# Attention and expert layer on eight cores: the query spreads of all units but the first, written into zeroed blocks by DMAs of 16-byte runs instead of by matmuls

## The chip, the cores and the metric

The kernel runs on the 8 NeuronCores of one Trainium2 chip. Each core works on 4 of the 32 batch rows and shares nothing with the others. The metric is the device time in microseconds of the slowest core, from one launch of the whole layer.

## The reference, cut to what matters

```
x: [32, 256, 128], H = 16 heads of width 8, clip distance R = 64
q, k, v = layernorm(x) @ W_qkv + b_qkv ;  q = q / sqrt(8)
dist  = clip(j - i, -64, 64) + 64
score = q . k  +  q[b, h, i, :] . rel_emb_k[dist[i, j], :]      # second term: this change
attn  = softmax(score)
ctx   = attn . v + attn . rel_emb_v[dist]
x     = x + ctx @ W_out + b_out
x     = x + sum over top-2 of 8 experts of  w_e * (silu(n @ w0_e) * (n @ w1_e)) @ wo_e,   n = layernorm(x)
```

## The kernel before, in words

A core's four batch rows are cut into 8 **units** (`NU`): a unit is one batch row and 8 of its 16 heads, in two groups `g2` of four heads. A unit has 8 **slots** of 32 query positions, so attention is 64 slots. Slots 28 to 83 also hold the expert matmuls of batch rows that are done, one half expert per slot at first, two at the end. PE, ACT, DVE and POOL each run a program written out slot by slot; waits on semaphores tie them together. Inside a slot the small steps are placed by half slots (`hs` is twice the slot's number, or one more), from the tables `PRE`, `FIRST` and `POST`.

In a slot `s`, PE writes the scores of its 32 positions: `scores` has two matmuls for q.k (L513) and sixteen small ones (L522) that add the relative term. These use `a1` as weights: for each octet of positions a block of 64 rows by 32 columns (8 places `q` times 4 heads), in which row `8q + d` holds element `d` of the query at place `q` and all else is zero, against shifted copies `ek` of the embedding. DVE takes the row maxima (L961), ACT the exponentials into `prob` (L808). PE then transposes `prob` (L534) one slot later and `prel`, the band near the diagonal, five slots later (L547). `prel` comes through DRAM on the SP queue: `store_p(s)` writes `prob` to `pscr` once ACT has finished the slot (L299), and `load_prel` at every even slot reads the two slots before it back, skewed, in four DMAs (L309), after the stores have landed. SP's program is in order too.

`a1` has two buffers, one for units of each parity. **A spread** makes half of a unit's `a1`: PE multiplies the constant `sel8` by the high and low part of the projected queries (L481, L482: four matmuls of 256 columns) into the bank `LX`, which copies each query to the rows of all 8 places, and DVE multiplies by the 0/1 mask `oct8` into `a1` (L905). Two spreads make a unit; the first unit's two run before slot 0 on other banks, the other 14 at the half slots `SPREAD0` to `SPREAD3`. All small steps share the bank `LX`: `lx_free` makes PE wait until the last result in it has been taken. The first slot of a unit waits for the unit's spreads:

```
                if n == 0:
                    pe.wait_ge(s_stk[2 * half], b + 1)
                    pe.wait_ge(s_stk[2 * half + 1], b + 1)
                    pe.wait_ge(s_a1, 2 * (u + 1))
```

Of the kernel before, what the change touches and what calls it, by code (L numbers as in the profile page):

```python
# [48 lines left out]
       "STACK1": -8, "SPREAD0": -6, "SPREAD1": -4, "STACK2": -2, "STACK3": 0, "SPREAD2": 8, "SPREAD3": 10}  # L49
FIRST = {("SUMS", 1): 1, ("NORM", 1): 6, ("ROWS_T", 1): 14, ("PROJECT", 1): 16, ("HI", 1): 18, ("LO", 1): 20,  # L50
         ("VALUES", 1): 19, ("STACK0", 1): 22, ("VALUES", 0): 2, ("STACK2", 0): 0, ("STACK3", 0): 4}
POST = {"CX0": -6, "CX1": 2, "CN_T": 4, "OUT_PROJ": 6, "NORM_2": 9, "XS": 10, "GATE": 12, "GE": 14, "GATE_SUM": 15, "WEIGHTS": 16}
FAR_T, FAR_P = 6, 12
# [35 lines left out]
def layer_program(nc, x, w_qkv, small, sel_in, ek_win, pick_in, w0, w1, wo, out):  # L89
    ctx = ExitStack()  # L90
    with ctx:
# [19 lines left out]
        sel8 = sb("sel8", [P, UB, GH, NG, 8, HD], F32R)  # L111
# [24 lines left out]
        a1 = sb("a1", [P, 2, S // 8, 8, GH])  # L136
        val = sb("val", [P, 2, NC, H, VS])
# [51 lines left out]

        pscr = nc.dram_tensor("pscr", [UH, NG, P, PW], F32, kind="Internal").ap()  # L190
# [21 lines left out]
        s_oct, s_masks, s_selr, s_sel8 = sem("s_oct"), sem("s_masks"), sem("s_selr"), sem("s_sel8")  # L212
# [8 lines left out]
        s_sp_ps, s_a1, s_a2 = sem("s_sp_ps"), sem("s_a1"), sem("s_a2")  # L221
        s_a2f = [sem(f"s_a2f{i}") for i in range(NG)]
# [17 lines left out]
        def repeated(half, g2):  # L240

            heads = ident[:, R * half + GH * HD * g2:R * half + GH * HD * g2 + GH * HD]
            return heads.rearrange("p (h d) -> p h d", d=HD).unsqueeze(2).to_broadcast([P, GH, 8, HD])
# [4 lines left out]
        def after(stage_, b):  # L248
# [5 lines left out]
        SPREAD = {before(f"SPREAD{k}", b): (UB * b + k // 2, k % 2) for b in range(NB) for k in range(4)  # L254
                  if b > 0 or k > 1}
# [13 lines left out]
        def _(sp):  # L269
# [41 lines left out]

            for slot in range(SLOTS + 1):
# [12 lines left out]
        def _(gp_):  # L325
# [69 lines left out]
            for g2 in range(NG):  # L395
                gp_.tensor_copy(sel8[:, 1, :, g2, :, :], repeated(1, g2)).then_inc(s_sel8, 1)
# [36 lines left out]
        def _(pe):  # L433
# [38 lines left out]
            def spread(u, k, o=LX):  # L472

                b, half = divmod(u, UB)
                pe.wait_ge(s_hi, b + 1)
                pe.wait_ge(s_lo, b + 1)
                if u == 1:
                    pe.wait_ge(s_sel8, NG)
# [249 lines left out]
        def _(act):  # L728
# [29 lines left out]
            def st_pre(hs):  # L758
                if hs in HI:
                    hi_parts(HI[hs])  # L760
                if hs in ROWS_T:
                    take_xnT(ROWS_T[hs])
# [433 lines left out]
```

## Time and profile before

| | |
|---|---|
| median of 3 runs | 272.17 us (272.17 to 272.42) |
| the profiled execution | 272.51 us, of which the slowest core's span is 270.7 us |
| span of the 8 cores | 268.0 to 270.7 us |
| PE / DVE / ACT / POOL busy | 92% / 65% / 53% / 33% of the span |
| DMA | 42,473 packets, 23.40 MB, nearly all on SP's queue |

The profile is of one execution on its slowest core, core 2. Times are us from the span's start. PE is the matmuls, PEld their weight loads, SPq the DMA issues of SP's program; L numbers are lines of the kernel. A busy PE is not PE at its peak, since neighbouring matmuls overlap. PEclk is the share of TensorE's full clock that was granted.

### The profile page before, as it was taken

Reading aid. Unit: us, or ns where it says so; the run is one execution under the profiler, and the core shown is the slowest. Engines: PE = TensorE matmul, PEld = TensorE weight load, DVE = VectorE, ACT = ScalarE, POOL = GpSimd, SP = SyncE. Lnnn points to the kernel's source line nnn. Section 1 sums busy time; section 2 is a strip of 40 time slices with the busy share of each in tenths; the row PEclk is TensorE's granted clock in tenths of the full one; section 3 lists DMA queues with packets and bytes.
Section 4 is the critical chain, followed back from the end, with each engine's and each line's share of the span. In section 5 each row is a group of like instructions: output and inputs, shape, how many; then the busy total and the mean of one; then the engine's idle time right before and its main releaser. Section 6 shows DMA issues by size and latency. Waiting matters only on the chain.

```text
span 270.7 us, 8901 instructions; the slowest of 8 cores (268.0 to 270.7 us)
## 1 busy us (share of the span) xinstructions
PE 247.8 (92%) x3470; PEld 209.1 (77%) x3470; DVE 176.2 (65%) x422; ACT 142.3 (53%) x321; POOL 89.0 (33%) x159
## 2 busy tenths in 40 slices
PE   6759979998898898999999999999999999888993
PEld 2337657786677687888998898888988889877993
DVE  4977754575576679447674686365657555379883
ACT  1135654746456475756575757575757572322220
POOL 4506999698022344702123154311111210010000
PEclk9765888999999999999999999999999999999999
DMA  6993543543455454434353444444444442000000
GB/s 120 268 281 107 114 102 74 116 118 71 101 107 118 87 105 80 75 71 91 63 91 59 88 91 96 75 90 90 73 76 88 92 92 41 2 0 4 19 2 19
DMA packets 42473, 23.40 MB, mean 86 GB/s; under 512 B 8512, under 2 KB 41664, under 8 KB 42432
## 3 DMA queue, kind: packets, MB, share of 16 engines
q1 hardware_dynamic: 42432, 22.84, 39.8%
q8 instruction: 28, 0.46, 0.8%
q14 instruction: 13, 0.11, 0.3%
HBM read 13.19 MB, written 9.63 MB: 84 GB/s over the span
## 4 chain that ended last, share of the span: by engine, by line
PE 68%; DMA 11%; DVE 10%; SPq 4%; issue 4%; ACT 2%; DVEq 0%; ACTq 0%
PE o_b L612 11%; PE pt_b L534 7%; PE s_b L522 6%; DMA pscr<-prob 6%; PE h_b L598 5%; PE rt_b L571 5%; PE s_b L513 4%; DMA prel<-pscr 4%; PE h_b L600 4%; PE h_b L599 4%; PE rt_b L547 4%; SPq L309 4%; PE rt_b L574 2%; DVE nmax L961 2%; PE lx_b L465 2%
## 5 line engine op out<-in xcount | busy, mean ns | idle before, releaser
L961 DVE TENSOR_REDUCE nmax<-s_b 128x2 f32<-128x512 f32 x50 | 34.5, 689 | 41.7 <-PE s_b L522 41.6
L808 ACT ACTIVATE prob<-s_b,nmax 128x256 f32<-128x256 f32 x100 | 42.0, 471 | 35.5 <-DVE nmax L961 35.5
L375 POOL TENSOR_TENSOR pm<-pT,tri 128x256 f32<-128x256 f32 x32 | 23.4, 732 | 91.6 <-ACT pT L816 89.7
L816 ACT ACTIVATE pT<-pt_b 128x512 f32<-128x512 f32 x64 | 38.3, 599 | 12.6 <-PE pt_b L534 11.2
L534 PE MATMUL pt_b<-small_sb,prob 128*128 128x128 f32 x256 | 39.8, 280 | 0.0
L612 PE MATMUL o_b<-wo_sb,ffn 128*128 128x128 f32 x256 | 34.2, 276 | 3.5 <-DVE resid L1053 3.4
L361 POOL TENSOR_TENSOR a<-qk,head 128x256 fp32r<-128x256 f32 x56 | 32.6, 614 | 10.1 <-ACT qk L748 10.1
L612 PEld LDWEIGHTS o_b<-wo_sb,ffn 128*128 128x128 f32 x256 | 31.2, 191 | 4.5 <-DVE ffn L1042 3.7
L598 PE MATMUL h_b<-xw_hi,w_hi 128*128 128x256 f32 x100 | 31.8, 318 | 0.0
L534 PEld LDWEIGHTS pt_b<-small_sb,prob 128*128 128x128 f32 x256 | 31.1, 146 | 0.4 <-issue 0.2
L547 PE MATMUL rt_b<-small_sb,prel 128*128 128x128 f32 x128 | 25.2, 279 | 4.2 <-DMA prel<-pscr 3.5
L824 ACT ACTIVATE rT<-rt_b 128x256 f32<-128x256 f32 x41 | 15.7, 384 | 25.2 <-PE rt_b L547 25.2
L513 PE MATMUL s_b<-qk,a 128*128 128x256 f32 x100 | 24.8, 330 | 3.8 <-DVE qk L955 3.4
L600 PE MATMUL h_b<-xw_hi,w_lo 128*128 128x256 f32 x100 | 28.2, 282 | 0.0
L599 PE MATMUL h_b<-xw_lo,w_hi 128*128 128x256 f32 x100 | 28.0, 280 | 0.0
L522 PE MATMUL s_b<-ek,a 64*32 64x72 f32 (+15 forms) x800 | 23.3, 291 | 0.0
L571 PE MATMUL rt_b<-pT,val 128*32 128x128 f32 x512 | 20.4, 275 | 1.8 <-issue 1.0
L839 ACT ACTIVATE ffn<-h_b 128x512 f32<-128x512 f32 x25 | 15.0, 601 | 11.2 <-PE h_b L600 11.2
L547 PEld LDWEIGHTS rt_b<-small_sb,prel 128*128 128x128 f32 x128 | 15.4, 142 | 6.7 <-issue 5.6
L598 PEld LDWEIGHTS h_b<-xw_hi,w_hi 128*128 128x128 f32 x100 | 18.8, 188 | 2.2 <-issue 0.7
L1036 DVE SCALAR_TENSOR_TENSOR ffn<-ffn,h_b 128x512 f32<-128x512 f32 x25 | 17.0, 681 | 5.2 <-ACT ffn L839 5.2
L1053 DVE SCALAR_TENSOR_TENSOR resid<-o_b,wf,resid 128x128 f32<-128x128 f32 x64 | 19.3, 343 | 1.3 <-PE o_b L612 1.3
(157 smaller groups left out, 489.6 us busy)
## 6 DMA issues: line engine op xcount, KB each, us to landing
prel<-pscr SPq DMA_DIRECT2D x128, 64.0 KB, 2.9
pscr<-prob SPq DMA_DIRECT2D x32, 160.0 KB, 3.0
pscr<-prob SPq DMA_DIRECT2D x16, 128.0 KB, 3.1
pscr<-prob SPq DMA_DIRECT2D x16, 96.0 KB, 3.1
prob<-w SPq DMA_DIRECT2D x1, 1024.0 KB, 11.1
ffn<-w SPq DMA_DIRECT2D x1, 1024.0 KB, 13.5
resid<-x SPq DMA_DIRECT2D x4, 128.0 KB, 5.9
out<-resid SPq DMA_DIRECT2D x4, 128.0 KB, 2.5
```

The costliest lines, as they stand in the source:

```text
L513: mm(o[:, g2, 0:S], a2[:, u % 2, g2, QS * n:QS * n + QS, :].rearrange("p q h -> p (q h)"), qk[:, b % 2, 2 * half + g2, 1, :], start=True, ...
L522: last = mm(o[32 * i:32 * i + 32, g2, k0:k0 + width], a1[rows, u % 2, oct_, :, :].rearrange("p q h -> p (q h)"), ek[rows, c, j0:j0 + width ...
L534: last = tr(PT[:, S * g2 + P * kc:S * g2 + P * kc + P], prob[:, v % 2, n, g2, P * kc:P * kc + P], ident)
L547: last = tr(RT[:, P * g2:P * g2 + P], prel[:, n, g2, :], ident)
L571: mm(o_of(g2, m), val[:, b % 2, kc, UH * half + GH * g2 + m, :], pT[:, k, :, g2, kc, m, :], start=(kc == 0), stop=False)
L598: mm(o_m, w01_hi[:, i, e, cols], xw_hi[:, b % 2, :], start=True, stop=False)
L599: mm(o_m, w01_hi[:, i, e, cols], xw_lo[:, b % 2, :], start=False, stop=False)
L600: last = mm(o_m, w01_lo[:, i, e, cols], xw_hi[:, b % 2, :], start=False, stop=True)
L612: last = mm(OB[:, D * c:D * c + D], act_of[j % RING][:, S * m + P * c:S * m + P * c + P], wo_sb[:, e, m, :], start=(m == 0), stop=(m == NM ...
L808: f(prob[:, u % 2, n, g2, :], logits(slot)[:, g2, 0:S], ACT.Exp, bias=nmax[:, slot % 2, g2:g2 + 1], scale=1.0).then_inc(s_exp, 1)
L816: f(pT[:, hu % 2, hp, :, :, :, :].rearrange("p x c h q -> p (x c) h q"), PT[:, :].rearrange("p (a q h) -> p a h q", a=NG * NC, h=GH), ACT. ...
L961: V.tensor_reduce(nmax[:, slot % 2, :], logits(slot)[:, :, 0:S], AX.X, ALU.max, negate=True).then_inc(s_mx, 1)
```

## The change

The 14 spreads of units 1 to 7 are gone, with their 56 matmuls, the 14 masked copies of DVE, and half of `sel8`. In their place, for each batch row, a new step `QROWS` transposes the projected queries back to position rows on PE (two 128x128 transposes into `LX`), ACT copies them to `qrow` with the elements reordered so that the four heads of a group lie side by side, and SP stores `qrow` to a DRAM buffer `qd` (`store_queries`, one DMA for a batch row). Then `load_queries` writes them into `a1`: for each unit, group and place one DMA of 8 partitions by 32 octets by 4 floats, so 256 runs of 16 bytes; 16 DMAs for a unit, 112 in all. They write only the places that are not zero; POOL zeroes the second buffer of `a1` once with a memset, and the first unit's spreads leave zeros in the other one. For unit `u` they are issued four at a time, behind the store and loads of slots 3, 4, 5 and 6 of unit `u - 1`.

```diff
 PRE = {"SUMS": -38, "NORM": -34, "ROWS_T": -30, "PROJECT": -26, "HI": -24, "LO": -22, "STACK0": -14, "VALUES": -13,
-       "STACK1": -8, "SPREAD0": -6, "SPREAD1": -4, "STACK2": -2, "STACK3": 0, "SPREAD2": 8, "SPREAD3": 10}
+       "STACK1": -8, "STACK2": -2, "STACK3": 0, "QROWS": -24}
+A1_SLOT = 3
...
+        def scr_queries(u, g2, place):
+            b, half = divmod(u, UB)
+            return bass.AP(qd.tensor, (b % 2) * S * D + place * D + (NG * half + g2) * GH * HD,
+                           [[GH, HD], [8 * D, S // 8], [1, GH]])
...
+            def store_queries(b):
+                sp.wait_ge(s_qr, b + 1)
+                if b >= 3:
+                    sp.wait_ge(s_a1d[0], 256 * (b - 2))
+                if b >= 2:
+                    sp.wait_ge(s_a1d[1], 256 * (b - 1))
+                sp.dma_start(qd[b % 2].rearrange("(c p) d -> p c d", p=P),
+                             qrow[:, :].rearrange("p (c d) -> p c d", c=NC)).then_inc(s_qst, 16)
+
+            def load_queries(u, g2, places):
+
+                if u >= 2:
+                    sp.wait_ge(s_s, UH * (u - 1))
+                sp.wait_ge(s_qst, 16 * (u // UB + 1))
+                sp.wait_ge(s_a1z, 1)
+                for q in places:
+                    rows = slice(R * g2 + HD * q, R * g2 + HD * q + HD)
+                    sp.dma_start(a1[rows, u % 2, :, q, :], scr_queries(u, g2, q)).then_inc(s_a1d[u % 2], 16)
+
             for slot in range(SLOTS + 1):
                 if slot < UH * NU:
                     store_p(slot)
                 t = slot - 1
                 if 0 <= t < UH * NU and t % 2 == 1:
                     load_prel(t // UH, t % UH - 1)
+                for hs in (2 * slot - 2, 2 * slot - 1):
+                    if hs in QROWS:
+                        store_queries(QROWS[hs])
+                u, k = slot // UH + 1, slot % UH - A1_SLOT
+                if u < NU and 0 <= k < 4:
+                    load_queries(u, k // 2, range(4 * (k % 2), 4 * (k % 2) + 4))
...
-            for g2 in range(NG):
-                gp_.tensor_copy(sel8[:, 1, :, g2, :, :], repeated(1, g2)).then_inc(s_sel8, 1)
+            gp_.memset(a1[:, 1, :, :, :], 0.0).then_inc(s_a1z, 1)
...
+            def query_rows(b):
+                pe.wait_ge(s_qk32, b * 2 + 2)
+                for c in range(NC):
+                    last = tr(LX[:, D * c:D * c + D], qk32[:, 0, P * c:P * c + P], ident)
+                last.then_inc(s_qr_ps, 1)
+                lx_taken.append((s_qr, b + 1))
...
-                    pe.wait_ge(s_a1, 2 * (u + 1))
+                    if u == 0:
+                        pe.wait_ge(s_a1, 2)
+                    else:
+                        pe.wait_ge(s_a1d[u % 2], 256 * ((u + 1) // 2))
...
-                if hs in SPREAD:
+                if hs in QROWS:
                     lx_free()
-                    spread(*SPREAD[hs])
+                    query_rows(QROWS[hs])
...
+            def take_queries(b):
+                act.wait_ge(s_qr_ps, b + 1)
+                if b >= 1:
+                    act.wait_ge(s_qst, 16 * b)
+                f(qrow[:, :].rearrange("p (y d h) -> p y h d", d=HD, h=GH),
+                  LX[:, 0:NC * D].rearrange("p (y h d) -> p y h d", d=HD, h=GH), ACT.Copy).then_inc(s_qr, 1)
...
-                if hs in SPREAD:
-                    take_spread(*SPREAD[hs])
```

On SP's queue, in slots 12 to 14 (the second unit's last half; `prel<-pscr` is `load_prel`, `pscr<-prob` is `store_p`, and what stands in brackets is what the row waits for). Before:

```order
L299 DMA pscr<-prob 128x2x160 [waits s_pr2,s_exp]
L309 DMA prel<-pscr 32x4x128 [waits s_rt_ps,s_pw1]
L309 DMA prel<-pscr 32x4x128 x3
L299 DMA pscr<-prob 128x2x160 [waits s_pr2,s_exp]
L299 DMA pscr<-prob 128x2x128 [waits s_pr3,s_exp]
L309 DMA prel<-pscr 32x4x128 [waits s_rt_ps,s_pw2]
L309 DMA prel<-pscr 32x4x128 x3
L299 DMA pscr<-prob 128x2x96 [waits s_pr3,s_exp]
```

and in the changed kernel, from slot 12's `load_prel` to slot 14's loads of queries (`a<-qd`):

```order
L320 DMA prel<-pscr 32x4x128 [waits s_rt_ps,s_pw1]
L320 DMA prel<-pscr 32x4x128 x3
L340 DMA a<-qd 8x32x4 [waits s_a1z,s_qst,s_s]
L340 DMA a<-qd 8x32x4 x3
L310 DMA pscr<-prob 128x2x160 [waits s_pr2,s_exp]
L340 DMA a<-qd 8x32x4 [waits s_a1z,s_qst,s_s]
L340 DMA a<-qd 8x32x4 x3
L310 DMA pscr<-prob 128x2x128 [waits s_pr3,s_exp]
L320 DMA prel<-pscr 32x4x128 [waits s_rt_ps,s_pw2]
L320 DMA prel<-pscr 32x4x128 x3
L340 DMA a<-qd 8x32x4 [waits s_a1z,s_qst,s_s]
L340 DMA a<-qd 8x32x4 x3
```

Eight loads of queries stand between slot 12's `load_prel` and slot 14's store, and four more behind slot 14's `load_prel`.

On PE, at the start of the third unit (slot 16): the band transposes and transposes of slot 15, then the scores with the unit's waits. Before:

```order
L547 MATMUL rt_b<-small_sb,prel 128x128 [waits s_pr1,s_cT,s_rt]
L547 MATMUL rt_b<-small_sb,prel 128x128
L534 MATMUL pt_b<-small_sb,prob 128x128 [waits s_pt,s_exp]
L534 MATMUL pt_b<-small_sb,prob 128x128 x3
L513 MATMUL s_b<-qk,a 128x256 [waits s_a2,s_a1,s_exp,s_stk1,s_stk0]
L513 MATMUL s_b<-qk,a 128x256
L522 MATMUL s_b<-ek,a 32x72 x2
L522 MATMUL s_b<-ek,a 32x80 x2
```

and in the changed kernel:

```order
L587 MATMUL rt_b<-small_sb,prel 128x128 [waits s_pr1,s_cT,s_rt]
L587 MATMUL rt_b<-small_sb,prel 128x128
L574 MATMUL pt_b<-small_sb,prob 128x128 [waits s_pt,s_exp]
L574 MATMUL pt_b<-small_sb,prob 128x128 x3
L553 MATMUL s_b<-qk,a 128x256 [waits s_a2,s_a1d0,s_exp,s_stk1,s_stk0]
L553 MATMUL s_b<-qk,a 128x256
L562 MATMUL s_b<-ek,a 32x72 x2
L562 MATMUL s_b<-ek,a 32x80 x2
```

The matmuls are the same; the scores' first matmul now waits for the DMAs' semaphore `s_a1d0` in the place of `s_a1`, DVE's.

On PE, behind the scores of slot 0: the stack matmuls of `STACK2` (`lx_b<-qk_hi,sel`), the scores of slot 1 (`h_b<-qk,a` and `h_b<-ek,a`), and the values matmul. Before:

```order
L465 MATMUL lx_b<-qk_hi,sel 128x256 [waits s_lo,s_hi,s_xnT]
L466 MATMUL lx_b<-qk_lo,sel 128x256
L465 MATMUL lx_b<-qk_hi,sel 128x256
L466 MATMUL lx_b<-qk_lo,sel 128x256
L513 MATMUL h_b<-qk,a 128x256 x2
L522 MATMUL h_b<-ek,a 32x104 x2
L522 MATMUL h_b<-ek,a 32x112 x2
L522 MATMUL h_b<-ek,a 32x120 x2
L522 MATMUL h_b<-ek,a 32x128 x2
L489 MATMUL lx_b<-wqkv_sb,xnT 128x128 [waits s_stk2]
L489 MATMUL lx_b<-wqkv_sb,xnT 128x128
L534 MATMUL pt_b<-small_sb,prob 128x128 [waits s_exp]
```

and in the changed kernel:

```order
L500 MATMUL lx_b<-qk_hi,sel 128x256 [waits s_lo,s_hi,s_xnT]
L501 MATMUL lx_b<-qk_lo,sel 128x256
L500 MATMUL lx_b<-qk_hi,sel 128x256
L501 MATMUL lx_b<-qk_lo,sel 128x256
L520 MATMUL lx_b<-small_sb,qk 128x128 [waits s_qk32,s_stk2]
L520 MATMUL lx_b<-small_sb,qk 128x128
L553 MATMUL h_b<-qk,a 128x256 x2
L562 MATMUL h_b<-ek,a 32x104 x2
L562 MATMUL h_b<-ek,a 32x112 x2
L562 MATMUL h_b<-ek,a 32x120 x2
L562 MATMUL h_b<-ek,a 32x128 x2
L526 MATMUL lx_b<-wqkv_sb,xnT 128x128 [waits s_qr]
```

The two transposes of the query rows now stand ahead of slot 1's scores, with a wait for ACT's copy of the stack (`s_stk2`), and the values wait for ACT's copy of the query rows (`s_qr`).

## Rows read from the trace of the kernel before

**Rows 1.** The page, part 1: busy us (share of the span) xinstructions.

```profile
PE 247.8 (92%) x3470; PEld 209.1 (77%) x3470; DVE 176.2 (65%) x422; ACT 142.3 (53%) x321; POOL 89.0 (33%) x159
```

**Rows 2.** Busy us (x instructions) by engine and stretch; clock, DMA share, GB/s.

```profile
40.00:60.00 20.00, 19.13 (x323) 15.38 (x324) 12.81 (x27) 11.10 (x24) 17.17 (x30) 0.93 0.46 102
60.00:80.00 20.00, 17.77 (x322) 13.88 (x320) 12.51 (x25) 11.48 (x25) 8.36 (x14) 1.00 0.45 96
160.00:180.00 20.00, 20.00 (x291) 17.68 (x289) 11.49 (x23) 13.54 (x31) 6.12 (x10) 1.00 0.41 78
```

**Rows 3.** Tile lx_b: ns (least/median/most) of the spread's masked copy.

```profile
L905 DVE TENSOR_TENSOR a<-lx_b,oct x14: 1056/1100/1132, 30.9 to 186.0; 128x512 f32<-128x512 f32 x14
```

**Rows 4.** Timeline of weight loads, around one spread in the full stretch.

```profile
180.84 0.19 PEld L481 LDWEIGHTS lx_b<-qk_hi,sel 128*128 128x128 f32 x1 [0.27 <-issue]
...
181.31 0.19 PEld L598 LDWEIGHTS h_b<-xw_hi,w_hi 128*128 128x128 f32 x1
...
182.04 0.24 PEld L547 LDWEIGHTS rt_b<-small_sb,prel 128*128 128x128 f32 x2
...
182.25 0.47 PEld L534 LDWEIGHTS pt_b<-small_sb,prob 128*128 128x128 f32 x4
```

**Rows 5.** DMA: queue (packets, MB, share), issue ns, and us to landing.

```profile
q1 hardware_dynamic: 42432, 22.84, 39.8%
...
L309 SPq DMA_DIRECT2D prel<-pscr x128: 320/431/3404, 27.3 to 225.4; - x128
...
DMA to landing us min/median/max: 1.9/2.9/5.1
...
L299 SPq DMA_DIRECT2D pscr<-prob x64: 359/377/1712, 20.8 to 219.8; - x64
```

**Rows 6.** Timeline around the start of the last unit: ACT, SP, PE.

```profile
189.64 0.84 ACT L808 ACTIVATE prob<-s_b,nmax 128x256 f32<-128x256 f32 x2 [0.81 <-DVE nmax L961]
...
179.44 3.60 SPq L299 DMA_DIRECT2D pscr<-prob  x2
...
190.97 1.86 SPq L309 DMA_DIRECT2D prel<-pscr  x4
...
193.70 0.48 PE L513 MATMUL s_b<-qk,a 128*128 128x256 f32 x2
```

**Rows 7.** Timeline around the start of the third unit: SP, then ACT and PE.

```profile
51.95 1.82 SPq L299 DMA_DIRECT2D pscr<-prob  x2
55.53 1.74 SPq L309 DMA_DIRECT2D prel<-pscr  x4
57.37 2.40 SPq L299 DMA_DIRECT2D pscr<-prob  x2
60.30 4.72 SPq L309 DMA_DIRECT2D prel<-pscr  x4
...
58.52 0.84 ACT L808 ACTIVATE prob<-s_b,nmax 128x256 f32<-128x256 f32 x2 [0.95 <-DVE nmax L961]
...
60.93 0.48 PE L513 MATMUL s_b<-qk,a 128*128 128x256 f32 x2
```

**Rows 8.** PE's gaps and the granted clock behind them; cores 2, 7.

```profile
38.32 0.41 PE L547 MATMUL rt_b<-small_sb,prel 128*128 128x128 f32 x2 [1.97 <-DMA prel<-pscr]
...
39.00:42.00 3.00, 3.00 (x26) 0.53 0.38 72
...
58.23 0.41 PE L547 MATMUL rt_b<-small_sb,prel 128*128 128x128 f32 x2 [1.32 <-DMA prel<-pscr]
...
59.00:62.00 3.00, 3.00 (x27) 0.50 0.47 72
62.00:65.00 3.00, 3.00 (x47) 0.50 0.35 89
```

**Rows 9.** Timeline of the first slot: ACT, PE.

```profile
20.66 0.60 ACT L748 ACTIVATE qk<-lx_b 128x512 fp32r<-128x512 f32 x1
...
20.24 0.80 PE L513 MATMUL h_b<-qk,a 128*128 128x256 f32 x2
```

More of the change, by code:

```diff
@@ L110, in layer_program @@
         sel = sb("sel", [P, 4, P], F32R)
-        sel8 = sb("sel8", [P, UB, GH, NG, 8, HD], F32R)
+        sel8 = sb("sel8", [P, GH, NG, 8, HD], F32R)
         oct16, oct8 = sb("oct16", [P, 16]), sb("oct8", [P, 8])
@@ L136, in layer_program @@
         a1 = sb("a1", [P, 2, S // 8, 8, GH])
+        qrow = sb("qrow", [P, NC * D])
         val = sb("val", [P, 2, NC, H, VS])
@@ L221, in layer_program @@
         s_sp_ps, s_a1, s_a2 = sem("s_sp_ps"), sem("s_a1"), sem("s_a2")
+        s_qr_ps, s_qr, s_qst, s_a1z = (sem(n) for n in ("s_qr_ps", "s_qr", "s_qst", "s_a1z"))
+        s_a1d = [sem(f"s_a1d{i}") for i in range(2)]
         s_a2f = [sem(f"s_a2f{i}") for i in range(NG)]
@@ L238, in layer_program, with repeated @@
             "s_h0", "s_h1", "s_th", "s_ag", "s_ug", "s_wo", "s_acc", "s_out"))
-        def repeated(half, g2):
-            heads = ident[:, R * half + GH * HD * g2:R * half + GH * HD * g2 + GH * HD]
+        def repeated(g2):
+            heads = ident[:, GH * HD * g2:GH * HD * g2 + GH * HD]
             return heads.rearrange("p (h d) -> p h d", d=HD).unsqueeze(2).to_broadcast([P, GH, 8, HD])
@@ L253, in layer_program @@
         STACK = {before(f"STACK{g}", b): (b, g) for b in range(NB) for g in range(4) if b > 0 or g > 1}
-        SPREAD = {before(f"SPREAD{k}", b): (UB * b + k // 2, k % 2) for b in range(NB) for k in range(4)
-                  if b > 0 or k > 1}
+        QROWS = {before("QROWS", b): b for b in range(NB)}
         VALUES = {before("VALUES", b): b for b in range(NB)}
@@ L470, in stack, with spread @@
                     lx_taken.append((s_stk[g], b + 1))
[L472 to L478, printed above, removed]
+            def spread(k, o):
+                pe.wait_ge(s_hi, 1)
+                pe.wait_ge(s_lo, 1)
                 for i in range(2):
-                    w = sel8[:, half, 2 * k + i, :, :, :].rearrange("p x q d -> p (x q d)")
-                    mm(o[:, S * i:S * i + S], w, qk_hi[:, b % 2, 0, :], start=True, stop=False)
-                    last = mm(o[:, S * i:S * i + S], w, qk_lo[:, b % 2, 0, :], start=False, stop=True)
+                    w = sel8[:, 2 * k + i, :, :, :].rearrange("p x q d -> p (x q d)")
+                    mm(o[:, S * i:S * i + S], w, qk_hi[:, 0, 0, :], start=True, stop=False)
+                    last = mm(o[:, S * i:S * i + S], w, qk_lo[:, 0, 0, :], start=False, stop=True)
                 last.then_inc(s_sp_ps, 1)
-                if o is LX:
-                    lx_taken.append((s_a1, 2 * u + k + 1))
+            def query_rows(b):
[4 more added lines that the diff above has]
+                lx_taken.append((s_qr, b + 1))
             def values(b):
@@ L629, in _ @@
             stack(0, 1, RT)
-            spread(0, 0, OB)
-            spread(0, 1, HP[:, 0, :])
+            spread(0, OB)
+            spread(1, HP[:, 0, :])
             def st_pre(hs):
@@ L762, in st_pre @@
                     take_xnT(ROWS_T[hs])
+                if hs in QROWS:
+                    take_queries(QROWS[hs])
                 if hs in STACK:
@@ L887, in take_qk @@
                     dve.wait_ge(s_hi, b)
+                    dve.wait_ge(s_qr_ps, b)
                 V.tensor_scalar(qk32[:, 0, :], o[:, 0:S], bqk_sb[:, 0:1], float(HD) ** -0.5,
@@ L940, in _ @@
             for g2 in range(NG):
-                V.tensor_copy(sel8[:, 0, :, g2, :, :], repeated(0, g2)).then_inc(s_selr, 1)
+                V.tensor_copy(sel8[:, :, g2, :, :], repeated(g2)).then_inc(s_selr, 1)
             dve.wait_ge(s_masks, 2)
@@ L949, in _ @@
             shifted_keys(0, range(3, 8))
-            take_spread(0, 0, OB)
+            take_spread(0, OB)
             dve.wait_ge(s_stk_ps, 2)
```

19 lines of the change are left out of this document (9 added, 10 removed).

## The prediction

> **What bounds the kernel now.** I read the page's busy line first, then the busy time by stretch, then the timeline at the starts of units, where the change puts its new wait. PE is busy for 92% of the span, DVE for 65% [rows 1]. By stretch, PE's idle time is 0.9 us between 40 and 60 us, 2.2 us between 60 and 80, and none between 160 and 180 [rows 2]. So PE's program, in its order, is the bound, and nothing that PE does can move into a hole: whatever holds PE up at one row holds up everything behind it. The DMA queue is not a bound (0.41 to 0.46 of the 16 engines' time), but its latency is long against a slot: a load of `prel` lands 2.9 us after its issue in the median, 1.9 at the least and 5.1 at the most, and one issue takes SP 0.43 us [rows 5], 0.47 from one to the next (four in 1.86 us) [rows 6].
>
> **What the change takes away.** In the full stretch the first weight load of a spread is at 180.84 and that of the next matmul behind it at 181.31 [rows 4]: a spread costs PE 0.47 us, and 14 are gone, 6.6 us. DVE loses 14 masked copies of 1.10 us [rows 3], 15.4 us. DVE is at 65%, so I count nothing for it beyond PE's share; if every copy stood on the path, another 8.8 us would come back. Two transposes cost PE 0.21 us (from 182.04 to 182.25, [rows 4]); the query rows need four pairs, 0.8 us. ACT's four copies of 256 columns take less than the 0.60 us of one of 512 [rows 9] and ACT is half idle; POOL's memset is needed only by slot 3. Both cost nothing, or 2.4 us if all of ACT's stood on the path.
>
> In slot 0 the query rows stand ahead of slot 1's scores and need the bank that ACT empties until 21.26 (20.66 + 0.60), while the scores began at 20.24 [rows 9]. That is 1.0 us, and the transposes, at the low clock there, 0.4 more; some of it goes into waits that slot 1 had anyway. I take +1.
>
> **What it adds: the last loads of a unit come too late.** The scores of a unit's first slot wait for all 16 loads, and the last four are issued behind slot 6's store and its four loads of `prel`. I follow the last unit [rows 6]. ACT ends slot 54 at 190.48 (189.64 + 0.84). The store and four loads of `prel` keep SP until 192.83. The four loads of queries then go at 192.9, 193.35, 193.8 and 194.3, and the last lands 2.9 us later, at 197.2. PE stood ready for the scores at 193.70: it waits 3.5 us. The rest of slot 55, which it had done by then, was all that it could do meanwhile. Four units begin in the full stretch: 14.0 us.
>
> Earlier the slots are shorter and SP itself falls behind. For the third unit [rows 7]: slot 12's `prel` is issued by 57.27, then four query loads to 59.15. Slot 13's store, at 57.37 before, goes at 59.2 and lands at 62.1; only then may slot 14's `prel` go (60.30 before), until 64.0. The last query load goes at 65.4 and lands at 68.3, against scores at 60.93: 7.3 us. I take this for the starts of the second and fourth units too: 21.9 us. While PE waits, the chain through DRAM catches up, so the 3.1 us of idle time of [rows 2] go into these waits: -3.
>
> **How long such a load takes.** No row shows runs of 16 bytes. A packet took 41 ns on average (39.8% of 16 engines' 270.7 us over 42,432 packets) at a mean of 538 bytes [rows 5]. By bytes alone 16 would cost 1 ns, so a load of 256 runs drains in between 0.02 and 0.65 us if it is spread over 16 engines. I take the upper end, since no row shows that a packet's time shrinks with its bytes. Against 0.47 us per issue, four loads end 0.7 us later than issue alone says; seven times, +4.9.
>
> The Trainium skill (DMA: Bandwidth & Descriptors, on why a DMA increments its semaphore by 16) says that a DMA issued from SP runs on the largest number of engines, up to 16, that divides the slowest dimension of both sides, and here that dimension is 8. No row of this trace shows a transfer with 8 partitions. By it a load would drain in up to 1.3 us instead of 0.65, and the seven waits would grow as in the second rival.
>
> **The clock.** A gap of 1.97 us of PE is followed by three microseconds at 0.53 of the clock, and on core 7 one of 1.32 us by six at 0.50 [rows 8]: 1.2 GHz instead of 2.4, which costs 1.4 to 3 us of a full PE. Each of the seven waits is longer than these gaps. I take 2.0 us each, +14; the bounds are 1.0 (PE not full behind the wait) and 3.4.
>
> **Sum**, against the profiled execution's 272.5 us: waits 14.0 + 21.9 - 3.0 = 32.9, drain 4.9, clock 14.0, start 1.0, query rows 0.8, spreads -6.6: +47.0, so 319.5. That execution was 0.3 us over the median of the runs shown, so 319 us.
>
> **Rivals.** *Short waits, still slower.* The loads are issued in 0.36 us and land after 1.9 us, the least of [rows 5]. Then the late waits are 2.1 us and the early ones 5.9, less the 3: 23.1; with the clock at 1.0 each, 7.0, no drain, and the other terms, -4.8: 298 us. For it: such small transfers carry little. Against it: the least of 128 landings would have to be the rule.
>
> *The 16-byte runs set the pace.* If a run costs an engine 41 ns and only 8 engines serve a load, one takes 1.3 us and 16 take 21. With half of a unit's stores and `prel` loads (4,096 packets by 41 ns over 16 engines, halved: 5.2 us) the queue needs 26 us from slot 3's store to the last load, and 2.4 more to land. The third unit has 9.0 us there (51.95 to 60.93, [rows 7]), the last 14.3 (179.44 to 193.70, [rows 6]). The waits become 19.6 and 14.3 us, 116 in all in the place of 40.8 with the drain, and the time about 395 us. It decides once a load takes more than its issue, 0.47 us, which on 8 engines is 15 ns for each run; half way, at 28 ns, it is about 350. Against it: the queue is less than half used, and 41 ns includes half a kilobyte of data.
>
> *The wait is hidden, and the kernel faster.* The last load lands within the 3.2 us between ACT's end of slot 54 and the scores [rows 6]. Then only 6.6 - 0.8 - 1.0 = 4.8 us count: 267 us. SP needs 2.35 us for the store and `prel` and 1.9 for the four loads before any has landed, so this fails even with a landing after no time; it needs SP to reach slot 6's work early, or an issue of 0.1 us.
>
> *Nothing measurable*: the waits would have to equal 4.8 us over seven units, 0.7 each; no row points there.
>
> **How the numbers follow.** The forecast, waits with clock loss at 305 to 335 us, 0.60; the pace of the 16-byte pieces 0.18; the short waits 0.17; hidden 0.04; nothing 0.01. The likeliest gives 319. Eight in ten reach from the short waits' 297 to a third of the way into the second rival, 360. All but the last two are slower: slower 0.95, within 0.2% (what a measurement of this kernel can tell from no change) 0.01, faster 0.04.
>
> **What the profile after would show.** In the list of waits, PE's scores (`s_b<-qk,a`, and `h_b` never, since units start on even slots) held by the DMA `a<-qd` seven times, 3 to 5 us late in the kernel and 6 to 9 early, about 38 us in all; PEclk at 0.5 behind each; SP issuing 112 DMAs of 4 KB at 0.4 to 0.5 us each, landing after about 3. Landings that grow within a burst of four, and loads of `prel` that come late for the band transposes, would mean the second rival; a landing near 2 us the short waits. A spread's 0.47 us is right if PE's instructions between two starts of units are shorter by 0.9 us. The forecast is wrong if SP's issue of these loads takes much more or less than 0.47 us, for it counts four times in every wait, or if the clock stays up through a wait of 3.5 us.

## The result: slower by a fifth, and the profile after

The changed kernel takes 331.11 us (median of 4 runs, 328.98 to 331.58), the kernel before 272.3 (272.17 to 272.91): 1.216 times as long, 95% interval 1.2128 to 1.2193, or 59 us more. 319 was predicted, with a range of 297 to 360.

From the page of the changed kernel, parts 1 to 3 and 6 (the rows of before are [rows 1, 5]):

```profile
PE 264.2 (80%) x3422; PEld 218.9 (66%) x3422; DVE 165.6 (50%) x408; ACT 145.0 (44%) x325; POOL 88.6 (27%) x158
...
PEclk9998966995599659985999699978998999999998
...
q1 hardware_dynamic: 73088, 23.82, 33.4%
...
prel<-pscr SPq DMA_DIRECT2D x128, 64.0 KB, 2.2
```

PE runs 48 matmuls fewer than before and is busy 16.4 us longer: the engine did not get more work, its clock fell. The rest of the time it stands still. DVE has the 14 copies fewer that were foreseen. The queue has 30,656 packets more and a smaller share of its engines' time.

Waits of PE, longest first (engine, what it waited with, for whom: us in total, times, longest us):

```profile
PE s_b L553 <- issue: 40.6, 7, 9.7
PE rt_b L587 <- DMA prel<-pscr: 4.6, 3, 3.6
PE o_b L652 <- DVE resid L1101: 3.4, 4, 1.1
PE s_b L553 <- DVE qk L1003: 2.6, 1, 2.6
```

L553 is the scores' first matmul (L513 before). Seven times, once at each start of a unit behind the first, it is held for a time for which the view names nobody: the query loads' landings are not matched with their issues in this trace (the page gives them no time to landing), so their wait reads as "issue". That the loads are what it waits for follows from the order in time, below. The seven are 9.68, 7.52, 9.13, 5.10, 3.73, 2.46 and 2.99 us, 40.6 together; averaged over the eight cores 23.8 us for the three early starts and 13.2 for the four late ones, 37.0.

The start of the last unit: SP's issues, ACT's exponentials and PE around them (start, duration, engine and line).

```profile
243.93 0.84 ACT L857 ACTIVATE prob<-s_b,nmax 128x256 f32<-128x256 f32 x2 [0.81 <-DVE nmax L1009]
...
244.79 0.38 SPq L310 DMA_DIRECT2D pscr<-prob  x1
245.27 1.83 SPq L320 DMA_DIRECT2D prel<-pscr  x4
247.22 1.97 SPq L340 DMA_DIRECT2D a<-qd  x4
249.28 0.41 SPq L310 DMA_DIRECT2D pscr<-prob  x1
...
247.64 0.60 PE L574 MATMUL pt_b<-small_sb,prob 128*128 128x128 f32 x4
251.24 0.47 PE L553 MATMUL s_b<-qk,a 128*128 128x256 f32 x2 [2.99 <-issue]
```

This is the chain that [rows 6] foretold. ACT is done with slot 54 at 244.77, the store goes at once, then the four loads of `prel`, then the four of queries, the last at 248.70 (each is 0.49 us behind the one before). In the trace's events the last of them lands at 251.03, 2.3 us later, and the scores start 0.2 us behind it. PE had been ready since 248.25.

The start of the third unit, SP's queue and PE:

```profile
68.47 1.87 SPq L340 DMA_DIRECT2D a<-qd  x4
70.44 0.41 SPq L310 DMA_DIRECT2D pscr<-prob  x1
70.95 1.85 SPq L320 DMA_DIRECT2D prel<-pscr  x4
72.90 1.97 SPq L340 DMA_DIRECT2D a<-qd  x4
74.97 0.41 SPq L310 DMA_DIRECT2D pscr<-prob  x1
75.50 2.04 SPq L340 DMA_DIRECT2D a<-qd  x4
77.64 0.41 SPq L310 DMA_DIRECT2D pscr<-prob  x1
78.15 1.83 SPq L320 DMA_DIRECT2D prel<-pscr  x4
80.09 1.97 SPq L340 DMA_DIRECT2D a<-qd  x4
82.16 0.41 SPq L310 DMA_DIRECT2D pscr<-prob  x1
...
75.08 0.66 PE L587 MATMUL rt_b<-small_sb,prel 128*128 128x128 f32 x2 [3.65 <-DMA prel<-pscr]
...
84.11 0.77 PE L553 MATMUL s_b<-qk,a 128*128 128x256 f32 x2 [7.52 <-issue]
```

From 68.47 to 82.6 SP issues one DMA after the other, with no pause longer than 0.12 us. The loads of `prel` at 70.95 stand behind four query loads, and PE waits 3.65 us for them; the last four query loads are issued by 82.06, and PE stands for another 7.52 us. In [rows 7] SP had pauses of 1.8 us (behind 53.77) and 0.5 us (behind 59.77), and another between the two stores that share the row at 57.37. SP's time for issuing, not the data, is what the early slots have run out of.

Stretches of the changed kernel (length, busy time of PE, PEld, DVE, ACT and POOL with counts, then clock, DMA share, GB/s), to be read beside [rows 2]:

```profile
75.00:92.00 17.00, 9.40 (x116) 7.47 (x116) 2.23 (x4) 3.36 (x7) 3.86 (x7) 0.50 0.35 70
...
200.00:240.00 40.00, 37.13 (x549) 31.73 (x549) 20.60 (x51) 23.26 (x54) 11.32 (x18) 0.91 0.40 80
```

Around the wait of 7.52 us (76.6 to 84.1) the granted clock is 0.50, 1.2 GHz in the place of 2.4, for all of the 17 us: it falls at 75, at the end of the wait for `prel`, and is back at 92, eight microseconds behind the start of the scores. Late it falls too, behind each wait of 2.5 to 5 us: from 218 to 225 us it is 0.52.

The issue of one load (ns, least/median/most), on core 5 and on core 2, and that of a load of `prel` on core 5:

```profile
L340 SPq DMA_DIRECT2D a<-qd x112: 263/482/1477, 32.8 to 248.7; - x112
...
L340 SPq DMA_DIRECT2D a<-qd x112: 264/357/1233, 30.0 to 229.2; - x112
...
L320 SPq DMA_DIRECT2D prel<-pscr x128: 308/424/1617, 30.4 to 282.1; - x128
```

The median is 357 or 358 ns on each of the cores 0, 2, 4 and 6, and 482 on each of 1, 3, 5 and 7; from one issue of a group to the next it is 0.40 and 0.52 us. The former end after 310 to 319 us, the latter after 324 to 330, and the latter set the time.

### The profile page after: what moved, and what is told of

Its sections match the earlier page's. It is cut to its first block, busy times and chain, and to the rows that moved or that the text cites. A ratio compares the mean times of both kernels' runs of the same rounds, so it can differ in the third digit from the quotient of the medians.

```text
span 329.8 us, 8922 instructions; the slowest of 8 cores (310.4 to 329.8 us)
## 1 busy us (share of the span) xinstructions
PE 264.2 (80%) x3422; PEld 218.9 (66%) x3422; DVE 165.6 (50%) x408; ACT 145.0 (44%) x325; POOL 88.6 (27%) x158
## 3 DMA queue, kind: packets, MB, share of 16 engines
q1 hardware_dynamic: 73088, 23.82, 33.4%
## 4 chain that ended last, share of the span: by engine, by line
PE 67%; issue 16%; DVE 8%; ACT 3%; DMA 3%; SPq 1%; DVEq 0%; ACTq 0%
PE o_b L652 9%; PE pt_b L574 8%; PE s_b L562 6%; PE s_b L553 6%; PE rt_b L611 5%; PE h_b L638 5%; PE rt_b L587 4%; PE h_b L640 3%; PE h_b L639 3%; DVE nmax L1009 2%; PE rt_b L614 2%; ACT prob L857 2%; PE lx_b L500 2%; DMA prel<-pscr 2%; PE h_b L562 1%
## 5 line engine op out<-in xcount | busy, mean ns | idle before, releaser
L553 PE MATMUL s_b<-qk,a 128*128 128x256 f32 x100 | 28.0, 367 | 44.1 <-issue 40.6
L411 POOL TENSOR_TENSOR pm<-pT,tri 128x256 f32<-128x256 f32 x32 | 23.8, 744 | 108.1 <-ACT pT L865 108.1
L553 PEld LDWEIGHTS s_b<-qk,a 128*128 128x128 f32 x100 | 17.9, 224 | 47.8 <-issue 45.1
L574 PE MATMUL pt_b<-small_sb,prob 128*128 128x128 f32 x256 | 43.5, 298 | 0.4 <-ACT pT L865 0.3
L397 POOL TENSOR_TENSOR a<-qk,head 128x256 fp32r<-128x256 f32 x56 | 32.9, 619 | 33.1 <-ACT qk L788 33.1
L574 PEld LDWEIGHTS pt_b<-small_sb,prob 128*128 128x128 f32 x256 | 33.9, 156 | 1.9 <-issue 1.7
L638 PE MATMUL h_b<-xw_hi,w_hi 128*128 128x256 f32 x100 | 33.8, 338 | 0.8 <-DVE ffn L1084 0.8
L587 PE MATMUL rt_b<-small_sb,prel 128*128 128x128 f32 x128 | 27.0, 295 | 6.3 <-DMA prel<-pscr 4.6
L639 PE MATMUL h_b<-xw_lo,w_hi 128*128 128x256 f32 x100 | 29.2, 292 | 0.0
L562 PE MATMUL s_b<-ek,a 64*32 64x72 f32 (+15 forms) x800 | 25.3, 313 | 0.0
L611 PE MATMUL rt_b<-pT,val 128*32 128x128 f32 x512 | 22.4, 296 | 1.4 <-issue 1.1
L639 PEld LDWEIGHTS h_b<-xw_lo,w_hi 128*128 128x128 f32 x100 | 20.1, 201 | 0.0
```

The costliest lines, as they stand in the source:

```text
L553: mm(o[:, g2, 0:S], a2[:, u % 2, g2, QS * n:QS * n + QS, :].rearrange("p q h -> p (q h)"), qk[:, b % 2, 2 * half + g2, 1, :], start=True, ...
L562: last = mm(o[32 * i:32 * i + 32, g2, k0:k0 + width], a1[rows, u % 2, oct_, :, :].rearrange("p q h -> p (q h)"), ek[rows, c, j0:j0 + width ...
L574: last = tr(PT[:, S * g2 + P * kc:S * g2 + P * kc + P], prob[:, v % 2, n, g2, P * kc:P * kc + P], ident)
L587: last = tr(RT[:, P * g2:P * g2 + P], prel[:, n, g2, :], ident)
L611: mm(o_of(g2, m), val[:, b % 2, kc, UH * half + GH * g2 + m, :], pT[:, k, :, g2, kc, m, :], start=(kc == 0), stop=False)
L638: mm(o_m, w01_hi[:, i, e, cols], xw_hi[:, b % 2, :], start=True, stop=False)
```

## The experiments

Each ratio is to the kernel before, run on the same chip. "Gaps" are PE's waits in front of the scores at the seven starts, the mean over the eight cores.

**Earlier loads.** The late waits should vanish if only the loads of slot 6 were late.

```
-A1_SLOT = 3
+A1_SLOT = 2
```

> The 16 loads of a unit are issued one slot earlier (behind slots 2 to 5 instead of 3 to 6); nothing else changes, the same packets go through the same queue. Theory A (the last four loads are issued too late, behind the store and the loads of prel of slot 6): the last burst now stands behind slot 5, where there are no loads of prel, so in the late units it lands before PE is at the scores and the four late waits (2.2 to 5.1 us in the changed kernel) go to nearly nothing, with the clock loss behind them; the early ones shrink by about 3 to 4 us each. Time about 285 us, between 275 and 300. Theory B (the 16-byte runs keep the queue busy and set the pace): the loads end a fixed time after they begin, so one slot earlier takes at most one slot, 2 to 3 us, from each wait and little of the clock loss: 310 to 320 us.

Measured: 304.34 us, 1.121 (1.1161 to 1.1259). The gaps at the four late starts fell from 13.2 to 1.4 us, and between the starts of slots 32 and 63 the time is that of before within half a microsecond for each eight slots. The three early ones fell from 23.8 to 9.8 only, and the clock still drops there:

```profile
40.00:60.00 20.00, 12.13 (x175) 9.11 (x176) 6.86 (x14) 7.08 (x15) 11.00 (x20) 0.83 0.38 74
150.00:200.00 50.00, 49.10 (x772) 42.85 (x771) 29.51 (x73) 33.05 (x77) 16.47 (x26) 1.00 0.43 88
```

So in the full stretch one slot of distance is enough, as the theory of the late loads has it; the result between the two expectations comes from the early units, in which SP has no room at either place.

**Half the runs.** The relative term of half the queries is left out, and each load has 128 runs of 16 bytes.

```
-                           [[GH, HD], [8 * D, S // 8], [1, GH]])
+                           [[GH, HD], [8 * D, S // 16], [1, GH]])
...
-                    sp.dma_start(a1[rows, u % 2, :, q, :], ...
+                    sp.dma_start(a1[rows, u % 2, 0:S // 16, q, :], ...
```

> Each of the 112 loads moves 128 runs of 16 bytes instead of 256: only the first 16 of 32 octets are loaded, so the relative term of the other half of the queries is left out in units 1 to 7. The number of issues and their places stay. Theory A (issues and their latency): time within 3 us of the changed kernel's 331. Theory B (runs set the pace): half of the packets' time goes, the waits at unit starts fall from 41 us in all to about 25, and with the clock the time falls by 20 us or more.

Measured: 323.28 us, 1.1899 (1.1846 to 1.1952); by the two ratios, 1.1899 and 1.216, that is 7 us less than the changed kernel, more than the 3 of theory A and far from the 20 of theory B. From one issue to the next it is 0.36 us on even cores and 0.485 on odd ones, 0.04 less than in the changed kernel, and the landing comes after 1.9 us in the place of 2.3; the gaps are 32.7 in the place of 37.0. Half the runs take away an eighth of the waits, nearly what four shorter issues and one earlier landing make seven times (3.9 us). If the runs set the pace, as in the second rival, the waits would have fallen by far more.

**No loads at all.** The 112 loads and PE's wait for them are left out, so the relative term of the later units is missing from the scores; the query rows and their stores stay, the spreads are gone.

```
-                for q in places:
-                    rows = slice(R * g2 + HD * q, R * g2 + HD * q + HD)
-                    sp.dma_start(a1[rows, u % 2, :, q, :], scr_queries(u, g2, q)).then_inc(s_a1d[u % 2], 16)
...
-                        pe.wait_ge(s_a1d[u % 2], 256 * ((u + 1) // 2))
+                        pe.wait_ge(s_a1z, 1)
```

> The 112 loads are left out, with PE's wait for them, so units 1 to 7 have no right relative term; the transposes of the query rows, ACT's copy and the store to DRAM stay. It prices what the change takes away and the query rows by themselves. By my sum (spreads -6.6, query rows +0.8, start +1.0) it runs in 267.5 us, 4.8 under the kernel before. If DVE's 14 masked copies stood on the path too, it is up to 8.8 us less, 259; if PE's spreads were hidden, it is 272 or more.

Measured: 273.36 us, 1.0055 (1.0018 to 1.0092). That is a miss: about 1.5 us over the kernel before, where 4.8 under it was expected. The spreads are gone, nothing waits for a load, and the kernel is still no faster than before. From the page of this run:

```profile
PE 245.4 (91%) x3422; PEld 205.5 (76%) x3422; DVE 164.6 (61%) x408; ACT 144.7 (53%) x325; POOL 88.6 (33%) x158
```

PE is busy for 2.4 us less than in [rows 1], but the span is 270.6 and was 270.7. By the median core, the scores of slot 0 begin 1.5 us later than before and those of slot 1 3.0 us. From slot 1 to slot 24, in which six of the 14 spreads stood, the time falls by 3.1 us; from slot 24 to slot 63, in which the other eight stood, by 1.5 us, in the place of the 3.8 of eight spreads. So by the traces the start loses 3.0 us and the rest wins 4.7. The runs' 1.5 us over before do not agree with that, and one trace of each kernel is not enough to settle 3 us: the median core of the kernel before ends at 269.9 us in its trace, and at 267.3 in its runs on the chip of this experiment. By the runs, with 3.0 us lost at the start, the rest wins 1.5.

The page's shares for the queue give a price for the small packets too: 35.7% of 270.6 us and 16 engines here, 33.4% of 329.8 in the changed kernel, 217 us of engines' time for 29,568 packets (28,672 of 16 bytes, and 896 of 4 bytes, eight for each load), 7.3 ns each; the trace's own records of the 16-byte packets give 8.2. That is how long one packet keeps an engine, and not how long a load is on its way. By the packets' start times in the changed kernel (core 5, medians of 28 groups), four loads begin to move 1.15 us behind the first issue and keep moving for 2.42 us, and the four issues are spread over 1.52: the packets of one load are spread over about 0.9 us, an estimate from the difference, and more than its issue takes. With half the runs it is about 0.5 (1.94 against 1.43).

**The clock, early and everywhere.** Matmuls that nobody reads fill PE's waits: ahead of the scores of the units 1 to 3 in the first kernel, and of the units 4 to 7 too in the second.

```
+                if n == 0 and 1 <= u <= 3:
+                    keep_busy((0, 24, 30, 32)[u])
```

> The changed kernel, with 24, 30 and 32 matmuls of 512 columns on zeros into the free bank o_b ahead of the scores of units 1, 2 and 3, which PE would otherwise spend waiting (5.6 to 9.7 us each). They take 0.22 us each at the full clock, 5.2 to 7 us. If the idle waits are what lowers the clock, PEclk stays near 1.0 behind these three starts and some 25 to 35 us of half clock go, worth 8 to 15 us: time 317 to 323. If the clock falls for another reason, or if the half clock costs little there since PE waits for others anyway, the time stays within 3 us of 331.

Measured: 326.8 us, 1.2043 (1.1981 to 1.2105), some 3 us under the changed kernel and less than the 8 to 15 of the expectation. On core 2 the clock of the stretch from 70 to 90 us rose from 0.74 to 1.00:

```profile
70.00:90.00 20.00, 18.98 (x305) 13.23 (x303) 7.84 (x17) 9.01 (x21) 4.79 (x9) 1.00 0.42 89
```

but the slots 0 to 16 took only 0.7 us less than in the changed kernel by the median core, and the slots 16 to 24 3.2 us less. The early slots wait for SP, and a faster PE is only earlier at the next wait. With the late starts filled as well:

```
+                if n == 0 and u >= 4:
+                    for _ in range((16, 15, 11, 12)[u - 4]):
+                        mm(o[:, 0, :], zeros[:, 0:P], zeros[:, :], start=True, stop=True)
+                    pe.wait_ge(s_a1d[u % 2], 256 * ((u + 1) // 2))
```

> The kernel with filled waits, and in addition 16, 15, 11 and 12 matmuls of 512 columns on zeros ahead of the scores of units 4 to 7, into the scores' own bank, once the exponentials before have read it; 2.4 to 3.5 us each, where PE waited 2.5 to 4.0 us in the median of the cores. If the idle waits lower the clock and the clock costs time in the full stretch, the half-clock stretches behind slots 32, 40, 48 and 56 (3.4 to 6.8 us each) go and units 4 to 7 get shorter by 1.4 to 2.7 us each beyond noise, 6 to 10 us in all: time 317 to 321. If not, it stays at the 327 of the kernel with the first three filled.

Measured: 317.95 us, 1.1744 (1.1698 to 1.179), where the clock's theory had it. In the late stage the clock is back (core 5; the changed kernel had 0.91 from 200 to 240):

```profile
190.00:230.00 40.00, 39.55 (x596) 33.19 (x596) 21.14 (x47) 24.27 (x57) 12.10 (x20) 1.00 0.40 78
```

By the two ratios, 1.2043 and 1.1744, filling the four late waits gives back 8.1 us, 2.0 for each, though the waits themselves are about as long as ever (matmuls fill them). The median core agrees: the slots 24 to 63 take 8.3 us less than with the first three waits filled. (Against the changed kernel it is 10.7, but the half clock behind slot 24 comes from the third wait, an early one.) The waits of the late stage are 13.2 us, and the clock behind them costs six tenths as much again.

**The memset later.** POOL's memset of `a1` moves behind its work for the first slot.

```
-            gp_.memset(a1[:, 1, :, :, :], 0.0).then_inc(s_a1z, 1)
...
+            gp_.memset(a1[:, 1, :, :, :], 0.0).then_inc(s_a1z, 1)
             for slot in range(SLOTS):
```

> POOL's memset of the second a1 buffer is moved from ahead of the memset of val to behind POOL's last setup copy; nothing else. In the changed kernel and in the kernel without loads, one small tensor_scalar of DVE (the first shifted key, 0.34 us before) took 2.6 us and ended with POOL's memset of val, and slot 0 began 1.5 to 1.9 us later in the median of the cores. If the memset put it there (theory M: DVE's instruction gets stuck behind POOL's two memsets, since they now stand back to back), slot 0 begins at about 17.2 us again and the time falls by 1.5 to 2 us of 331. If the start is late by chance of the DMAs' arrival, nothing changes.

Measured: 330.07 us, 1.2183 (1.2142 to 1.2223). Slot 0's scores start at 17.9 us by the median core (19.0 in the changed kernel, 17.1 before, 18.4 to 19.1 in the other kernels with the early memset), and the end does not show it: the ratio's interval holds the changed kernel's. What it cost at the start is told by DVE's row in the changed kernel, beside POOL's:

```profile
6.49 0.94 POOL L431 MEMSET a<- 128x1024 f32 x1
7.38 1.80 POOL L432 MEMSET val<- 128x2048 f32 x1
...
6.49 3.03 DVE L989 CAST sel<-small_sb 128x256 fp32r<-128x256 f32 x2
9.44 0.31 DVE L972 TENSOR_SCALAR ek<-prob,oct 128x192 f32<-128x192 f32 x1
```

In the kernel before the same two casts took 0.69 us, and it was the operation behind them that lay beside the memset of `val` for 1.93 us. A cast or `TENSOR_SCALAR` of DVE that lies beside a POOL memset ends with it, within 0.4 us in both kernels. Not every DVE operation does: on core 2 of the changed kernel the casts were through before the memsets began, and two `SCALAR_TENSOR_TENSOR` beside the memset of `val` took their usual 0.87 us. The Trainium skill (SBUF — State Buffer, on who interferes with whom) puts that down to a port that the two engines share and that one of them holds; no run here separates the port from another cause.

**The loads from POOL.** The loop of loads is moved, line for line, from SP's program into POOL's, and goes through POOL's own queue.

> The 112 loads of queries are issued from POOL's queue, at the same slots of POOL's program, instead of from SP's; the same packets. Theory A (SP's time: its issues stand behind the stores and loads of prel and behind each other): SP's program is that of before plus four stores, POOL is 27% busy and reaches slot 6 without waiting for ACT's exponentials; the seven waits (37 us in the mean of the cores) shrink to under 15 us in all and the time is 285 to 300 us. Theory B (packets): the same packets through the same engines, so 320 us or more. A third way: an issue from POOL costs much more than the 0.36 to 0.48 us from SP, then the a2 products and far masks of POOL come late, and the time is over 331.

Measured: 346.88 us, 1.2746 (1.2689 to 1.2803). Core 1's issues, and how they stand in POOL's program:

```profile
L419 POOL DMA_DIRECT2D a<-qd x112: 661/661/898, 36.6 to 263.5; - x112
...
79.89 2.32 POOL L384 TENSOR_TENSOR a<-qk,head 128x256 fp32r<-128x256 f32 x4
82.17 0.72 POOL L398 TENSOR_TENSOR pm<-pT,tri 128x256 f32<-128x256 f32 x1
82.83 2.66 POOL L419 DMA_DIRECT2D a<-qd  x4
```

An issue holds POOL for 661 ns, on every core alike, and POOL's masked copies and margins queue behind it: the gaps are 57.8 us. That is the third way of the expectation. All cores end within 339 and 345 us. So what puts the odd cores behind the even ones is the longer issue: from POOL the issue is the same on all, and so, nearly, is the end.

**The spreads of half the units only.** From the kernel before: units 1 to 3 keep their spreads, and units 4 to 7 get theirs by the loads, starting at slot 1 of the unit before; `qrow` takes the place of a zero tile, no memset.

```
-                    pe.wait_ge(s_a1, 2 * (u + 1))
+                    if u < U_DMA:
+                        pe.wait_ge(s_a1, 2 * (u + 1))
+                    else:
+                        pe.wait_ge(s_a1d[u % 2], 256 * ((u - U_DMA) // 2 + 1))
```

> From the kernel before: units 0 to 3 keep their spreads on PE and DVE; only units 4 to 7 get their a1 by the DMAs, 64 in all, issued at slots 1 to 4 of the unit before (two slots earlier than in the changed kernel), query rows and stores for batch rows 2 and 3 alone, no memset. Theory A says that the loads cost nothing once SP gets to them in time: no wait at a unit's start, and the gain is what the kernel without loads gained over before in units 4 to 7, 0.6 + 0 + 0.4 + 0.4 = 1.4 us: ratio to before 0.993 to 1.0. Theory B (the loads hold up prel and the stores on the queue): band transposes wait, ratio over 1.01.

Measured: 271.04 us, 0.9978 (0.9946 to 1.001), the same as before, in theory A's range. The gaps are 0.2 us. The loads cost nothing that can be measured where SP has room and starts early, and what the eight spreads gave back with them is no more than 0.5%.

**Earlier still.** The loads start at slot 1 of the unit before (slot 2 for the third unit).

```
-A1_SLOT = 3
+A1_SLOT = [0, 1, 2, 1, 1, 1, 1, 1]
```

> The four slots in which SP issues the loads of a unit start at slot 1 of the unit before (slot 2 for the third unit, whose query rows are stored no earlier) in the place of slot 3; all else is as changed. Theory A, SP's queue is the bound of the early units: from slot 11 to 15 of the changed kernel SP issued one DMA after the other without a pause, so an earlier place moves the same 7.9 us of issues onto the same queue, and PE waits for the loads of prel instead; little is gained over a start at slot 2 (304 us): 297 to 304. Theory B, only the place was late: the waits at the second and fourth unit vanish, 285 to 292.

Measured: 292.64 us, 1.0647 (1.0584 to 1.071). The gaps fall to 4.7 us, 2.9 of them at the third unit, whose start was moved no further than before. But the slowest core's waits show where part of them went:

```profile
PE rt_b L588 <- DMA prel<-pscr: 13.7, 5, 5.8
PE s_b L554 <- issue: 5.5, 3, 3.4
```

Both theories have their part. The time is where theory B put it (290 by the ratio), and the waits at the starts go, as the place would have it; in exchange the slowest core's PE waits 13.7 us for `prel` (4.6 on that of the changed kernel), as with a queue that is full wherever the loads stand in it.

**Two queues.** As the last, but SP issues eight loads of a unit, and ACT's program the other eight, two in each of four slots.

```
+                u = slot // UH + 1
+                k = slot % UH - A1_SLOT[u % NU]
+                if u < NU and 0 <= k < 4:
+                    load_queries(u, 1, range(2 * k, 2 * k + 2))
```

> As the run with the loads starting at slot 1, but SP issues only the eight loads of the first pair of heads (four in each of two slots), and ScalarE's program issues the other eight, two behind the exponentials of each of four slots. Theory A, SP's serial issue is the bound of the early units: 8 issues less for SP in 22 us, 3.9 us, so the waits there shrink to 1 or 2 us each and the clock stays up more: 278 to 288. Theory B, an issue costs the engine that makes it 0.36 to 0.48 us wherever it stands, and ACT is on the chain from the scores to the next spread of copies in the short slots: what SP gives back ACT loses, 295 to 304. Theory C, landings of two queues disturb each other on the eight engines: over 304.

Measured: 288.88 us, 1.052 (1.0443 to 1.0598). No start of a unit waits for its loads any more, on any core. The third unit's slots (16 to 24) take 21.7 us by the median core, against 25.2 in the run before and 22.0 in the kernel before: with four microseconds of issues off its queue, SP keeps up. Most of what is left of the loss is in the second unit, 31.1 us against 22.3:

```profile
57.93 0.43 SPq L329 DMA_DIRECT2D qd<-qrow  x1
...
61.13 0.86 ACTq L855 DMA_DIRECT2D a<-qd  x2
62.09 0.60 ACT L876 ACTIVATE pT<-pt_b 128x512 f32<-128x512 f32 x1 [6.55 <-issue]
...
62.83 1.08 PE L575 MATMUL pt_b<-small_sb,prob 128*128 128x128 f32 x4 [6.34 <-ACT pT L876]
```

ACT's first load for the third unit waits until the query rows are in DRAM, stored at 57.93 and landed before 61.13, and PE's transposes wait for the copy behind it. In this unit the order of ACT's program is in the way, and not the time of the issues; the loads of the second batch row would have to stand later in it. It was not tried, since the kernel without any loads is no faster than the kernel before (1.0055), and no order of the loads alone can be expected to win more.

## Why the prediction was right, and where its sizes were off

**What bounds the kernel**: right for the waits. Every wait of PE at a start came out in the time. It was not right for PE's work: what PE no longer does in the full stretch came out by less than half (below).

**The late waits**, 14.0 foreseen: 13.2 measured, and the chain of [rows 6] was the one seen. Inside it the landing was off: 2.3 us, and not 2.9 plus 0.7 of drain. The first run took these waits away by moving the loads one slot forward.

**The early waits**, 21.9, less 3.0: 23.8 measured, without a saving elsewhere: PE's waits for `prel` were 3.5 us before and 4.6 after. The mechanism was SP's backlog, as written, and the run with two queues shows it. The term of -3.0 failed: the chain through DRAM did not catch up during a wait, since SP, which drives it, was the one that was late.

**The drain**, +4.9: as a term of its own it is not there. A load's drain had been bounded from 0.02 to 0.65 us and the upper end taken; its packets are spread over about 0.9 us, so the drain is even longer, but it is part of the 2.3 us to landing, where the prediction set 0.7 us on top of 2.9. The half runs show what it is worth: 0.4 us of each landing for half of the packets. Waits and drain together, 37.8 foreseen and 37.0 measured (40.6 on the slowest core), agree because two misses cancel: the drain and the longer landing that are not there, and the saving of 3 us and the shorter early waits that were too hopeful. That is luck. The issues from one to the next are 0.52 us on odd cores and 0.40 on even ones, on either side of the 0.47 taken, and the gaps are 41.0 and 32.9 us. The sum is right, its split is not.

**Number of engines.** The trace's events show eight landings for each of the query loads and sixteen for each load of `prel`: eight engines serve a load whose slowest dimension is 8, as the Trainium skill has it (DMA: Bandwidth & Descriptors, on why a DMA increments its semaphore by 16). A packet keeps its engine for about 8 ns; the second rival needed 15. How much earlier a load would land on sixteen engines no run shows.

**The clock**, +14: the two runs with filled waits put it at 11.3 us at the least (331.1 of the changed kernel, against 1.1744 of 272.3, which is 319.8): 2.0 for each of the late waits, as taken, and about 1.1 for the early ones, whose half clock lay in slots that waited for SP anyway. At the most it is 18.8 us: with the same 3422 matmuls, PE is busy for 264.2 us in the changed kernel and for 245.4 without loads. Right in size.

**The start**, +1.0: 1.9 us for slot 0's scores and 1.4 more until slot 1's (from 17.90 to 20.24 before, from 18.93 to 22.69 after). The 1.4 is the wait for the bank and the transposes, as worked out from [rows 9]. The other part had not been foreseen. The memset was costed at nothing, for the reason that nothing needs it early; with it moved, slot 0 came 0.5 to 1.2 us earlier, by which of the kernels with the early memset it is compared with. Where the rest of the 1.9 comes from was not isolated.

**The spreads**, -6.6, or -5.8 with the query rows: too hopeful. In the kernel without loads the time behind slot 1 falls by 1.5 us by the runs and by 4.7 by the traces, and the start, which costs about 3 us, takes most or all of it back. From slot 24 on 0.2 us came back for each spread, not 0.47; the six early ones gave back 3.1 us by the traces, 0.5 each. [Rows 2] said that PE is never idle there, and from that each of its microseconds was taken to count. The slots behind a spread are not that simple: in the first run, in which the late loads are early enough, the slots 32 to 48 take 0.5 us less than before with four spreads fewer. What holds them then was not isolated. It may be the chain from a slot's scores over the maximum and the exponential to its bank, but no run took that chain apart.

From the terms: 40.6 for the gaps of the slowest core, 11 to 14 for the clock (by the runs, and by the median core from slot 0 to slot 63), 3.3 for the start, and between 1.5 and 4.7 back for the spreads less the query rows: 50 to 56 of the 59 us. What remains, about 3 to 8 us, was not separated by a run. The pages bound it: against the kernel without loads PE is idle for 40.4 us more (329.8 - 264.2 against 270.6 - 245.4), which is the gaps, and busy for 18.8 us more, which is matmuls at the lower clock, and together that is the whole 59. So the remainder is most likely clock that the filled waits did not give back. The forecast's 47.0 was short by 12: 1 to 4 for the spreads, 2.3 for the start, 2.8 for waits on the slowest core (40.6 against 37.8), and the rest most likely clock.

**The rivals**: the short waits (298 us) were nearer on the landing (1.9 against the measured 2.3) and right on the issue of even cores, but even those cores waited 32.9 us, where it had 23.1, and ended after 310 us or more. The runs' pace (350 to 395) is excluded by the half runs and by the 8 ns of a packet. The hidden wait needs an earlier place, and even where it was had, for units 4 to 7, it won nothing that can be measured.

## What to carry to other kernels

Count what a change adds to the queue that issues, by number of DMAs and not by bytes: 112 loads of 4 KB took SP 0.36 to 0.49 us each, and SP had no such time in the short slots. A matmul that stands in a full stretch of PE is not worth its length until a run without it says so: in the full stretch here a spread of 0.47 us gave back 0.2. And a wait of 2.5 us or more on TensorE cost over one and a half times its length in the full stretch, once itself and once in the clock behind it, which a few matmuls that nobody reads can save when nothing else can.

## What the runs showed of the hardware beyond that

- The issue of a load of 256 runs from SP takes 357 to 361 ns on the even cores and 480 to 486 on the odd ones, in every run; one of `prel` takes 423 to 432 on both. The cause is open. From ACT's queue it is 344 and 434 on most cores (two queues), from POOL's 661 on all.
- Packets of 16 bytes keep an engine for about 8 ns, against 41 ns for the mean packet of before: a packet's time does shrink with its bytes. A load of 256 of them still takes about 0.9 us from its first packet to its last on eight engines, so it is not the engines' busy time that spaces them.
- Half the runs in a load shorten its issue by less than 0.04 us (323 and 444 ns), and its landing by 0.4 us.
- Two DVE casts of 256 columns took 3.03 us beside two POOL memsets, and 0.69 us (kernel before) or 0.48 us (core 2 of the changed kernel) without.
